# Two layers of attention and mixtures of experts on one core: the last head stage ahead of layer 1's first experts, and another order of the gathers

## The chip, the cores and the metric

The kernel runs on one core of a Trainium2 chip. The engines run side by side and wait for each other on semaphores: TensorE (PE: matmuls and transposes, its weight loads are PEld), VectorE (DVE), ScalarE (ACT), GpSimd (POOL, which here issues the indirect transfers) and SyncE (SP, which only issues transfers). The metric is the device time in microseconds (us); lower is better. The kernel before has a median of 1861.12 us over 3 runs (1859.26 to 1861.79).

## The reference

x has 8 batches of 1024 tokens of 128 features. Each of two layers normalises x, computes an attention s and a mixture of experts g from the normalised x, and adds s * silu(g) to x:

```python
xn = layernorm(x)                      # layer 0
s  = softmax(Q K^T / sqrt(128)) V      # per batch, from xn
g  = silu(moe0(xn))                    # 8 experts of width 128, the best 2 per token
x  = x + s * g
xn = layernorm(x)                      # layer 1
s  = groupnorm(sum over 8 heads of (Q K^T * decay)^T V)    # silu(rope(.)) for Q and K, silu for V
g  = silu(moe1(xn) + shared(xn))       # 32 experts of width 64, the best 4 per token
x  = x + s * g
```

Both mixtures pick experts per token from a router (a product with a small matrix, the largest k of each row). In layer 1 an expert has room for 4096 rows of (token, choice), in the reference's order of tokens, and drops what goes beyond.

## The kernel before

Data are held 128 tokens to a tile, a batch is 8 tiles. The batches are in two halves, 0 to 3 and 4 to 7 (PER = 4). ORDER (line 47) is the order of the stages on every engine, and each engine's block walks through it:

- ("A", batches): layer 0's attention, with its routing.
- ("M", (layer, half)): the experts' mixture. The rows of one half of the batches lie sorted by expert in DRAM (rows_in). A group is 4 tiles of 128 rows: SP loads it (xe), PE transposes it, multiplies it by gate and up, transposes the hidden values, multiplies by down; ACT and DVE copy, take the silu and scale; ACT's queue stores the answers (rows_out). Three buffers of xe and of ye. A half has 18 groups in layer 0 and 40 in layer 1. PE reads the expert numbers of four groups at a time (read_experts).
- ("L", b): the heads of batches b and b+1 in layer 1: the normalised x transposed (xT1, also stored to d_xT), router logits, and the shared expert, stored to d_z. If an R stage follows, its first chunk is projected in L (coming), and R begins warm; without that R projects its first chunk before anything else.
- ("R", batches): retention, layer 1's attention, in 8 chunks a batch: Q, K and V of one chunk are projected, rotated, transposed, multiplied, and a state is carried from chunk to chunk. TensorE is busy for most of it.

In every stage DVE and ACT do other work in steps: one step a group in M, four a chunk in R, four in an L. BESIDE (line 68) lists it in order, and what is left of a list is done at the stage's end (rest; in R at the end of the batch):

- ("G", l, b), the block end of batch b in layer l (back0, back1): ACT loads tx (x) and ts (s) in its first step and takes the silu of the gathered halves in the first and second; DVE multiplies and adds in its second and third (end_block). In layer 0, of 7 steps, the statistics and the root follow in the third and fourth, the norm in the fifth and sixth, and the stores of x and of the normalised x in the seventh. In layer 1, of 4 steps, the last one waits for y_ready and stores y.
- ("N", b, h), half a group norm of batch b: 5 steps.
- ("E", b), 3 steps, and ("K", b), 1 step: layer 1's routing of batch b (choose, index, weights) and the mask of its chosen experts.
- ("S", l, j), slots: the place in rows_in of each row of batch j, 3 steps in layer 1. At its end r_slot is raised, which POOL's scatters wait for.
- ("free", n): n steps with nothing.

RANKS_R, RANKS_M, ROW_R and STEPS_R say at which chunk or group the rankings (PE multiplies the mask by triangular ones, DVE copies and adds up), the row of expert numbers and the table (base of each expert) are made. The table of a half needs the rankings of its four batches, and the slots need the table.

TRANSFERS (line 51) is POOL's order. ("S", l, batches) scatters: 128 rows an instruction from sc to rows_in, 32 instructions a batch in layer 1, after its own load of sc, and after r_slot. ("G", l, batches) gathers: 128 rows an instruction from rows_out to yk, adding them up, 32 a batch in layer 1 and 16 in layer 0. The first gather of a half waits until all of that half's rows_out are stored; a gather in layer 0 waits until the block end two batches before has used yk; in layer 1 yk is filled from d_z first (z_of).

SP's queue is in ORDER's order too: at M its xe loads, after the waits for the scatters of that half; at L and R the loads of the transposed x for coming batches (transposed_in), and the stores of ret.

Of the kernel before, what the change touches and what calls it, by code (L numbers as in the profile page):

```python
# [44 lines left out]


ORDER = [("A", (0, 1, 2, 3, 4, 5)), ("M", (0, 0)), ("A", (6, 7)), ("L", 0), ("R", (0,)), ("L", 2), ("R", (1,)),
         ("M", (0, 1)), ("R", (2,)), ("L", 4), ("M", (1, 0)), ("L", 6), ("R", (3, 4)), ("M", (1, 1)), ("R", (5, 6, 7))]


TRANSFERS = [("S", 0, (0, 1, 2, 3)), ("G", 0, (0, 1, 2, 3)), ("S", 0, (4, 5, 6, 7)), ("S", 1, (0, 1, 2)), ("G", 0, (4, 5)),
             ("S", 1, (3,)), ("G", 0, (6, 7)), ("G", 1, (0,)), ("S", 1, (4, 5, 6, 7)),
             ("G", 1, (1, 2, 3, 4, 5, 6, 7))]

RANKS_R = {0: {5: 0, 6: 1}, 1: {0: 2, 1: 3}, 3: {0: 6, 1: 7}}
RANKS_M = {(1, 0): {4: 4, 12: 5}}
ROW_R = {0: (1, 0, 1), 1: (2, 1, 0), 3: (2, 1, 1)}


STEPS_R = {0: {(0, 0): ("table", 0, 1), (4, 3): ("mask", 1, 0), (5, 3): ("mask", 1, 1)},
           1: {(0, 3): ("mask", 1, 3), (1, 0): ("table", 1, 0)},
           3: {(0, 3): ("mask", 1, 7), (1, 0): ("table", 1, 1)}}

# [4 lines left out]
          ("L", 2): [("E", 2), ("K", 2)],  # L72
          ("R", 1): [("E", 3), *(("S", 1, j) for j in range(PER)), ("N", 0, 0), *free(2), ("N", 1, 1)],
          ("M", (0, 1)): [("N", 1, 0)],
          ("R", 2): [*free(12), ("G", 0, 4), ("G", 0, 5), ("N", 2, 1)],
          ("L", 4): [("E", 4), ("K", 4)],
          ("M", (1, 0)): [("E", 5), ("G", 0, 6), ("K", 5), ("G", 0, 7), ("N", 2, 0)],
          ("L", 6): [("E", 6), ("K", 6)],
          ("R", 3): [("E", 7), *(("S", 1, PER + j) for j in range(PER))],
          ("R", 4): [("N", 3, 1), ("N", 3, 0), ("G", 1, 0), *free(8), ("N", 4, 1)],  # L80
          ("M", (1, 1)): [("N", 4, 0), *free(16), ("G", 1, 1)],
          ("R", 5): [*free(1), ("G", 1, 2), *free(10), ("G", 1, 3), ("N", 5, 1)],
          ("R", 6): [("N", 5, 0), ("G", 1, 4), *free(6), ("G", 1, 5), ("N", 6, 1)],
          ("R", 7): [("N", 6, 0), ("G", 1, 6), *free(6), ("G", 1, 7), ("N", 7, 1)]}


def constants():
# [22 lines left out]
def two_layer_block(nc, a, out):  # L110
    ctx = ExitStack()
    with ctx:
# [509 lines left out]
        def _(act):  # L622
# [78 lines left out]
            def beside(kind, k):  # L701
                for what, *of in BESIDE.get((kind, k), ()):
                    if what == "G":
                        yield from back(*of)
                    elif what == "N":
                        yield from normed(*of)
                    elif what == "E":
                        yield from route(*of)
                    else:
                        yield from range({"free": of[0], "K": 1, "S": (1, 3)[of[0] % 2]}[what])  # L710

            def transposed_sb(b, h):
                act.wait_ge(xT_ps[0], 2 * b + h + 1)
# [256 lines left out]
        def _(dve):  # L970
# [219 lines left out]
            def beside(kind, k):  # L1190
                for what, *of in BESIDE.get((kind, k), ()):
# [4 lines left out]
                    elif what == "E":  # L1196
                        yield from route(*of)
                    elif what == "S":
                        yield from router_slots(*of)
                    elif what == "K":  # L1200
                        router_mask(1, *of)
                        yield
                    else:
                        yield from range(of[0])

# [109 lines left out]
            def mixture(key, at):  # L1315
# [11 lines left out]
                for n in range(first, end + 2):  # L1327
# [26 lines left out]
                    if n - first in RANKS_M.get(key, {}):  # L1354
                        router_ranks(1, RANKS_M[key][n - first])
                        router_values(1, RANKS_M[key][n - first])
                    step(work)
                rest(work)

# [149 lines left out]
        def _(pe):  # L1509
# [122 lines left out]
            def mixture(key):  # L1632
# [64 lines left out]
                for n in range(first, end + 3):  # L1697
# [10 lines left out]
                    if n - first in RANKS_M.get(key, {}):  # L1708
                        pe.wait_ge(r_got[1], RANKS_M[key][n - first])
                        ranks(1, RANKS_M[key][n - first])  # L1710

            def project(b, i, j):
                n = b * NT + i
# [232 lines left out]
```

## Time and profile before

| | us |
|---|---|
| median of 3 runs | 1861.12 |
| the profiled execution | 1863.47 |
| its span | 1861.6 |
| PE busy (matmuls) | 1642.8 (88%) |
| POOL busy | 1056.5 (57%) |
| DVE busy | 1111.1 (60%) |
| ACT busy | 961.9 (52%) |
| mean granted TensorE clock | 0.944 |

The profile shows one execution. A span is from its first to its last instruction. Busy shares are means over stages that have different limits; which wait ends last in a stage is seen in the rows below. In the rows, "[2.12 <-PE psum L1774]" is idle time of that engine just before the instruction, and what ended it. A line's number is that of the kernel's file.

### The profile page before, as it was taken

To read this page: it belongs to the slowest core of one execution; us is meant where nothing else is said; L and a number is where in the kernel's file an instruction comes from. 1 tells how busy PE (TensorE), PEld (TensorE's weight loads), DVE (VectorE), ACT (ScalarE), POOL (GpSimd) and SP (SyncE) were. 2 spreads that over 40 slices of the span, in tenths; PEclk is the share of its full clock that TensorE was granted. 3 is DMA by queue.
4 is the path that set the end of the run, shared out by engine and by line. 5 is a ranking of instruction groups with operands and counts; after the bars stand their busy time and mean duration, and the time that the engine had idled before them with its cause. 6 is when DMAs were issued, how large, how long until landed. Compare 5 with 4: busy or idle time off the path is not lost.

```text
span 1861.6 us, 33368 instructions
## 1 busy us (share of the span) xinstructions
PE 1642.8 (88%) x11440; PEld 1447.6 (78%) x11440; DVE 1111.1 (60%) x2756; ACT 961.9 (52%) x1685; POOL 1056.5 (57%) x918
## 2 busy tenths in 40 slices
PE   6999998998998898997977888999858789989977
PEld 4777777776887787887867877988848779989866
DVE  4555753554776796664747648856534465656635
ACT  3555552365663655355544545566534355656634
POOL 0000770187486058757770028777788888888860
PEclk9999998999998999998988999999979899999988
DMA  4433435636342112683446773212169964343430
GB/s 135 168 119 120 156 131 182 198 85 187 92 134 74 57 38 91 183 190 74 132 109 194 200 196 62 67 58 100 53 131 234 213 138 80 56 97 60 80 51 12
DMA packets 245841, 220.47 MB, mean 118 GB/s; under 512 B 20784, under 2 KB 215728, under 8 KB 245680
## 3 DMA queue, kind: packets, MB, share of 16 engines
q0 software_dynamic: 64128, 63.75, 16.8%
q1 hardware_dynamic: 95632, 87.47, 16.0%
q10 hardware_dynamic: 85920, 67.12, 11.4%
q8 instruction: 98, 1.61, 0.4%
q14 instruction: 63, 0.52, 0.1%
HBM read 102.38 MB, written 115.88 MB: 117 GB/s over the span
## 4 chain that ended last, share of the span: by engine, by line
PE 37%; POOL 34%; DVE 11%; issue 10%; DMA 4%; ACT 3%; ACTq 0%; SPq 0%; POOLq 0%; DVEq 0%
POOL yk L610 22%; POOL rows_in L569 10%; PE psum L1667 4%; PE psum L1563 4%; PE psum L1574 4%; PE psum L1748 3%; PE psum L1691 2%; PE psum L1625 2%; PE psum L1738 2%; PE psum L1656 2%; DMA xe<-rows_in 2%; PE psum L1774 1%; PE psum L1798 1%; PE psum L1767 1%; PE psum L1727 1%
## 5 line engine op out<-in xcount | busy, mean ns | idle before, releaser
L610 POOL DMA_INDIRECT yk<-rows_out,slots x384 | 586.9, 1528 | 222.4 <-issue 115.8
L569 POOL DMA_INDIRECT rows_in<-sc,slots x384 | 405.1, 1055 | 117.8 <-issue 88.4
L925 ACT ACTIVATE qT<-psum 128x512 f32<-128x512 f32 x256 | 139.8, 595 | 145.6 <-PE psum L1738 140.8
L1389 DVE TENSOR_TENSOR v<-psum,causal 128x512 f32<-128x512 f32 x128 | 87.4, 690 | 196.5 <-PE psum L1748 196.5
L817 ACT COPY xT<-psum 128x512 f32<-128x512 f32 x256 | 144.5, 593 | 99.8 <-PE psum L1729 93.5
L1738 PE MATMUL psum<-ident,xT 128*128 128x128 f32 x1024 | 139.8, 281 | 57.6 <-ACT qT L925 57.4
L1727 PE MATMUL psum<-w_hi,x_hi 128*128 128x512 f32 x384 | 170.6, 444 | 14.7 <-DVE ret L1402 6.6
L1738 PEld LDWEIGHTS psum<-ident,xT 128*128 128x128 f32 x1024 | 119.6, 144 | 73.3 <-issue 66.2
L1667 PE MATMUL psum<-gu,xeT 128*128 x928 | 162.4, 321 | 0.0
L776 ACT COPY xeT<-psum 128x512 f32<-128x512 f32 x116 | 67.9, 586 | 181.9 <-PE psum L1656 181.4
L1729 PE MATMUL psum<-w_hi,x_lo 128*128 128x512 f32 x384 | 153.0, 398 | 0.0
L1728 PE MATMUL psum<-w_lo,x_hi 128*128 128x512 f32 x384 | 152.2, 396 | 0.0
L1339 DVE TENSOR_TENSOR hm<-sg,psum 128x256 f32<-128x256 f32 (+1 forms) x116 | 58.4, 504 | 152.8 <-ACT sg L783 150.6
L1656 PE MATMUL psum<-ident,xe 128*128 128x128 f32 x464 | 79.1, 297 | 77.8 <-DMA xe<-rows_in 62.3
L564 POOL COPY sc<-wk 128x4 f32<-128x4 f32 x96 | 30.7, 320 | 205.8 <-DVE slots L1128 132.3
L1667 PEld LDWEIGHTS psum<-gu,xeT 128*128 128x128 f32 x928 | 138.8, 204 | 6.2
L1748 PE MATMUL psum<-qT 128*128 128x128 f32 x1024 | 142.1, 296 | 0.0
L1748 PEld LDWEIGHTS psum<-qT 128*128 128x128 f32 x1024 | 135.7, 208 | 1.4
L738 ACT COPY pT<-psum 128x512 f32<-128x512 f32 x128 | 68.8, 589 | 126.4 <-PE psum L1625 126.3
L1574 PEld LDWEIGHTS psum<-v,pT 128*128 128x128 f32 x1024 | 120.4, 192 | 12.1 <-issue 8.0
L1574 PE MATMUL psum<-v,pT 128*128 128x128 f32 x1024 | 125.9, 276 | 4.2 <-DVE ret L1249 3.9
L1563 PE MATMUL psum<-xT,qT 128*128 128x512 f32 x256 | 123.0, 605 | 2.3 <-DVE ye L1352 2.3
(182 smaller groups left out, 3420.4 us busy)
## 6 DMA issues: line engine op xcount, KB each, us to landing
xe<-rows_in SPq DMA_DIRECT2D x116, 264.0 KB
rows_out<-ye ACTq DMA_DIRECT2D x116, 256.0 KB, 3.2
rows_in<-gu SPq DMA_DIRECT2D x44, 480.0 KB
sc<-d_xn POOLq DMA_DIRECT2D x32, 256.0 KB, 3.6
rows_in<-sc,slots POOLq DMA_INDIRECT x384
yk<-rows_out,slots POOLq DMA_INDIRECT x384, 3.6
rows_in<-gu SPq DMA_DIRECT2D x11, 432.0 KB, 6.2
xa<-L_attn_X SPq DMA_DIRECT2D x8, 512.0 KB, 5.2
```

The costliest lines, as they stand in the source:

```text
L569: nc.gpsimd.indirect_dma_start(rows_in[layer][part_h], bass.IndirectOffsetOnAxis(ap=slots[layer][b][:, j:j + 1], axis=0), sc[at][:, t, :], ...
L610: nc.gpsimd.indirect_dma_start(back_place(layer, b)[:, t, :], None, rows_out[layer][part_of(b)], bass.IndirectOffsetOnAxis(ap=slots[layer] ...
L817: nc.scalar.copy(rp[j // 2][:, (j % 2) * BANK:(j % 2 + 1) * BANK], bank[j % 2]).then_inc(t_raw, 1)
L925: nc.scalar.activation(dst[:, h * BANK:(h + 1) * BANK], bank[2 + j % 2], ACT.Silu).then_inc(t_tT, 1)
L1563: ins = mm(bank[(g % 2) * 2 + h], columns(qT[b % 2], q), columns(xT[b % 2], h, BANK), start=True, stop=True)
L1574: ins = mm(bank[6][:, 0:D], columns(pT[g % 2], k), v0[b % 2][:, k, :], start=k == 0, stop=k == NT - 1)
L1667: ins = mm(columns(ps, t, 2 * f), columns(xeT[:, n % 2, :], t), weights[:, bass.ds(at, 2 * f)], start=True, stop=True)
L1727: mm(bank[j % 2], x_hi[:, n % 2, :], w1_hi[:, j // 2, half], start=True, stop=False)
L1728: mm(bank[j % 2], x_hi[:, n % 2, :], w1_lo[:, j // 2, half], start=False, stop=False)
L1729: mm(bank[j % 2], x_lo[:, n % 2, :], w1_hi[:, j // 2, half], start=False, stop=True).then_inc(t_proj, 1)
L1738: ins = transpose(columns(bank[2 + q_or_k], k), columns(rp[q_or_k], h * HB + k), ident[:])
L1748: ins = mm(columns(bank[product_bank[h]], k), columns(rQT, m), columns(rKT, m), start=True, stop=True)
```

## The change

Three of the tables change, and with them where a step is done:

- In ORDER the stages L4, M10, L6 become L4, L6, M10.
- In TRANSFERS the gathers of layer 0's batches 4 to 7 come in one go, ahead of the scatters of layer 1's batch 3; the scatters of batches 4 to 7 come next, and all eight gathers of layer 1 last.
- The rankings of batches 4 to 7, the table of the second half (new kind of step, "T") and its row (ROW_M) are all made in M10, and so are the masks, the routings of 6 and 7 and the slots of batches 4 to 7; R3 has none of it left. BESIDE is laid out anew from R2 on.

```diff
@@ -45,23 +45,22 @@
 ORDER = [("A", (0, 1, 2, 3, 4, 5)), ("M", (0, 0)), ("A", (6, 7)), ("L", 0), ("R", (0,)), ("L", 2), ("R", (1,)),
-         ("M", (0, 1)), ("R", (2,)), ("L", 4), ("M", (1, 0)), ("L", 6), ("R", (3, 4)), ("M", (1, 1)), ("R", (5, 6, 7))]
+         ("M", (0, 1)), ("R", (2,)), ("L", 4), ("L", 6), ("M", (1, 0)), ("R", (3, 4)), ("M", (1, 1)), ("R", (5, 6, 7))]
 
-TRANSFERS = [("S", 0, (0, 1, 2, 3)), ("G", 0, (0, 1, 2, 3)), ("S", 0, (4, 5, 6, 7)), ("S", 1, (0, 1, 2)), ("G", 0, (4, 5)),
-             ("S", 1, (3,)), ("G", 0, (6, 7)), ("G", 1, (0,)), ("S", 1, (4, 5, 6, 7)),
-             ("G", 1, (1, 2, 3, 4, 5, 6, 7))]
+TRANSFERS = [("S", 0, (0, 1, 2, 3)), ("G", 0, (0, 1, 2, 3)), ("S", 0, (4, 5, 6, 7)), ("S", 1, (0, 1, 2)),
+             ("G", 0, (4, 5, 6, 7)), ("S", 1, (3,)), ("S", 1, (4, 5, 6, 7)), ("G", 1, (0, 1, 2, 3, 4, 5, 6, 7))]
 
-RANKS_R = {0: {5: 0, 6: 1}, 1: {0: 2, 1: 3}, 3: {0: 6, 1: 7}}
-RANKS_M = {(1, 0): {4: 4, 12: 5}}
-ROW_R = {0: (1, 0, 1), 1: (2, 1, 0), 3: (2, 1, 1)}
+RANKS_R = {0: {5: 0, 6: 1}, 1: {0: 2, 1: 3}}
+RANKS_M = {(1, 0): {1: 4, 4: 5, 8: 6, 12: 7}}
+ROW_R = {0: (1, 0, 1), 1: (2, 1, 0)}
+ROW_M = {(1, 0): (16, 1, 1)}
 
 STEPS_R = {0: {(0, 0): ("table", 0, 1), (4, 3): ("mask", 1, 0), (5, 3): ("mask", 1, 1)},
-           1: {(0, 3): ("mask", 1, 3), (1, 0): ("table", 1, 0)},
-           3: {(0, 3): ("mask", 1, 7), (1, 0): ("table", 1, 1)}}
+           1: {(0, 3): ("mask", 1, 3), (1, 0): ("table", 1, 0)}}
 
@@ -72,16 +71,17 @@
-          ("R", 2): [*free(12), ("G", 0, 4), ("G", 0, 5), ("N", 2, 1)],
-          ("L", 4): [("E", 4), ("K", 4)],
-          ("M", (1, 0)): [("E", 5), ("G", 0, 6), ("K", 5), ("G", 0, 7), ("N", 2, 0)],
-          ("L", 6): [("E", 6), ("K", 6)],
-          ("R", 3): [("E", 7), *(("S", 1, PER + j) for j in range(PER))],
-          ("R", 4): [("N", 3, 1), ("N", 3, 0), ("G", 1, 0), *free(8), ("N", 4, 1)],
-          ("M", (1, 1)): [("N", 4, 0), *free(16), ("G", 1, 1)],
-          ("R", 5): [*free(1), ("G", 1, 2), *free(10), ("G", 1, 3), ("N", 5, 1)],
-          ("R", 6): [("N", 5, 0), ("G", 1, 4), *free(6), ("G", 1, 5), ("N", 6, 1)],
-          ("R", 7): [("N", 6, 0), ("G", 1, 6), *free(6), ("G", 1, 7), ("N", 7, 1)]}
+          ("R", 2): [*free(8), ("G", 0, 4), *free(2), ("G", 0, 5), ("G", 0, 6)],
+          ("L", 4): [("E", 4), ("G", 0, 7)],
+          ("L", 6): [("E", 5), ("K", 4)],
+          ("M", (1, 0)): [*free(1), ("K", 5), ("E", 6), ("K", 6), ("E", 7), ("K", 7), *free(3), ("T", 1), *free(3),
+                          *(("S", 1, PER + j) for j in range(PER)), ("N", 2, 1)],
+          ("R", 3): [("N", 2, 0), *free(14), ("N", 3, 1)],
+          ("R", 4): [("N", 3, 0), *free(14), ("N", 4, 1), *free(2), ("G", 1, 0)],
+          ("M", (1, 1)): [("N", 4, 0), *free(8), ("G", 1, 1), *free(14), ("G", 1, 2)],
+          ("R", 5): [*free(12), ("G", 1, 3), ("N", 5, 1), *free(6), ("G", 1, 4)],
+          ("R", 6): [("N", 5, 0), *free(8), ("G", 1, 5), *free(4), ("N", 6, 1)],
+          ("R", 7): [("N", 6, 0), ("G", 1, 6), *free(7), ("G", 1, 7), ("N", 7, 1)]}
...
@@ DVE, beside @@
+                    elif what == "T":
+                        router_table(1, *of)
+                        yield
...
@@ DVE, mixture @@
                         router_ranks(1, RANKS_M[key][n - first])
                         router_values(1, RANKS_M[key][n - first])
+                    if key in ROW_M and n - first == ROW_M[key][0]:
+                        router_row(*ROW_M[key][1:])
...
@@ PE, mixture @@
                         pe.wait_ge(r_got[1], RANKS_M[key][n - first])
                         ranks(1, RANKS_M[key][n - first])
+                    if key in ROW_M and n - first == ROW_M[key][0]:
+                        pe.wait_ge(r_got[1], max(RANKS_M[key].values()) + 1)
+                        expert_row(*ROW_M[key][1:])
+                if key in ROW_M:
+                    pe.wait_ge(r_tab[ROW_M[key][1]], ROW_M[key][2] + 1)
```

ACT's list of steps gets "T" as one empty step.

## Rows read from the trace of the kernel before

**Rows 1.** The page, chain of work that ended last, shares of the span.
```profile
PE 37%; POOL 34%; DVE 11%; issue 10%; DMA 4%; ACT 3%; ACTq 0%; SPq 0%; POOLq 0%; DVEq 0%
```

**Rows 2.** Stretches: length, busy us (instructions) of PE, PEld, DVE, ACT, POOL; clock, DMA, GB/s.
```profile
932.86:961.06 28.20, 21.73 (x96) 15.24 (x97) 11.20 (x43) 10.08 (x14) 23.02 (x18) 0.80 0.46 115
961.06:1095.56 134.50, 112.36 (x913) 107.84 (x913) 87.48 (x273) 67.36 (x136) 8.06 (x6) 0.93 0.69 185
1095.56:1125.86 30.30, 25.64 (x121) 18.21 (x122) 15.63 (x50) 13.47 (x22) 19.98 (x13) 0.89 0.67 178
1125.86:1344.70 218.84, 207.82 (x1517) 192.15 (x1515) 152.60 (x285) 129.21 (x223) 174.73 (x171) 0.97 0.24 66
1368.80:1503.15 134.35, 110.19 (x880) 106.70 (x881) 68.40 (x174) 58.01 (x127) 112.72 (x74) 0.92 0.96 217
...
961.06:1055.36 94.30, 73.44 (x568) 69.45 (x569) 63.88 (x211) 47.54 (x91) 8.06 (x6) 0.90 0.67 179
...
1062.74:1087.43 24.69, 24.69 (x222) 24.49 (x221) 14.64 (x41) 13.36 (x30) 0.00 (x0) 1.00 0.82 216
```

**Rows 3.** Timeline of PE: start, us, instruction; starts of R2, M10 and M11.
```profile
810.97 0.47 PE L1727 MATMUL psum<-w_hi,x_hi 128*128 128x512 f32 x1 [1.99 <-DVE x_lo L1365]
...
961.06 1.09 PE L1656 MATMUL psum<-ident,xe 128*128 128x128 f32 x4 [2.79 <-issue]
...
1368.83 1.11 PE L1656 MATMUL psum<-ident,xe 128*128 128x128 f32 x4 [24.13 <-DMA xe<-rows_in]
```

**Rows 4.** Timeline of POOL: first scatter of batch 4, next gather, last gather.
```profile
1170.69 1.85 POOL L569 DMA_INDIRECT rows_in<-sc,slots  x1 [0.28 <-POOL sc L564]
...
1364.55 1.61 POOL L610 DMA_INDIRECT yk<-rows_out,slots  x1 [0.30 <-issue]
...
1803.57 1.55 POOL L610 DMA_INDIRECT yk<-rows_out,slots  x1 [0.30 <-issue]
```

**Rows 5.** Timeline of DVE in R2: the last operation of chunks 1 to 5.
```profile
841.31 0.35 DVE L1402 TENSOR_SCALAR ret<-psum,undecay 128x128 f32<-128x128 f32 x1 [2.12 <-PE psum L1774]
...
854.48 0.35 DVE L1402 TENSOR_SCALAR ret<-psum,undecay 128x128 f32<-128x128 f32 x1 [2.12 <-PE psum L1774]
...
877.17 0.32 DVE L1402 TENSOR_SCALAR ret<-psum,undecay 128x128 f32<-128x128 f32 x1
...
893.24 0.35 DVE L1402 TENSOR_SCALAR ret<-psum,undecay 128x128 f32<-128x128 f32 x1
...
911.15 0.35 DVE L1402 TENSOR_SCALAR ret<-psum,undecay 128x128 f32<-128x128 f32 x1
```

**Rows 6.** Timelines of DVE and ACT: the waits of batch 4's block end.
```profile
871.37 0.69 DVE L1149 TENSOR_TENSOR yk<-yk,ts 128x512 f32<-128x512 f32 x1 [6.73 <-DMA ts<-d_s]
...
877.28 0.30 ACT L625 ACTIVATE std<-mv,eps 128x8 f32<-128x8 f32 x1 [9.34 <-DVE mv L986]
```

**Rows 7.** Timelines of DVE and ACT: ends of chunks in R6 and R7, a late gather.
```profile
1631.27 0.35 DVE L1402 TENSOR_SCALAR ret<-psum,undecay 128x128 f32<-128x128 f32 x1
...
1652.53 0.35 DVE L1402 TENSOR_SCALAR ret<-psum,undecay 128x128 f32<-128x128 f32 x1
...
1662.94 0.35 DVE L1402 TENSOR_SCALAR ret<-psum,undecay 128x128 f32<-128x128 f32 x1 [2.00 <-PE psum L1774]
...
1784.89 0.35 DVE L1402 TENSOR_SCALAR ret<-psum,undecay 128x128 f32<-128x128 f32 x1 [2.12 <-PE psum L1774]
...
1799.53 0.63 ACT L637 ACTIVATE yk<-yk 128x512 f32<-128x512 f32 x1 [16.66 <-DMA yk<-rows_out,slots]
...
1814.68 0.35 DVE L1402 TENSOR_SCALAR ret<-psum,undecay 128x128 f32<-128x128 f32 x1 [0.86 <-PE psum L1774]
```

**Rows 8.** DVE: two groups of M10 around a mask, and a slot operation (R3).
```profile
1001.01 0.42 DVE L1339 TENSOR_TENSOR hm<-sg,psum 128x256 f32<-128x256 f32 x1 [1.30 <-ACT sg L783]
...
1007.78 0.42 DVE L1339 TENSOR_TENSOR hm<-sg,psum 128x256 f32<-128x256 f32 x1 [3.38 <-ACT sg L783]
...
L1122 DVE TENSOR_TENSOR pick<-pick,val 128x1024 f32<-128x1024 f32 x4 | 4.9, 1224 | 0.1
```

More of the change, by code:

```diff
@@ L709, in beside @@
                     else:
-                        yield from range({"free": of[0], "K": 1, "S": (1, 3)[of[0] % 2]}[what])
+                        yield from range({"free": of[0], "K": 1, "T": 1, "S": (1, 3)[of[0] % 2]}[what])
             def transposed_sb(b, h):
```

## The prediction

> **What bounds the kernel now.** I read the chain of waits first. It names TensorE (PE) for 37% and GpSimd (POOL) for 34% [rows 1]: neither is the bound everywhere, so each stage has to be read by itself. I name the stages by ORDER: A, M00, A, L0, R0, L2, R1, M01 and R2 end at 932.86 us; then come L4, M10, L6, R3 with R4, M11, and R5 to R7. The table of stretches [rows 2] has PE busy 207.8 us of 218.8 in R3 with R4: retention is TensorE's. M10 is not: its first 26 groups take 94.3 us, 3.63 each, and ten plain ones later 24.69 us, 2.47 each, with PE busy throughout. What differs is the work that VectorE (DVE) does beside the first ones. Then the waits of PE [rows 3]: 24.13 us ahead of M11, for rows that the scatters of batches 4 to 7 have not delivered, and 2.8 or 2.0 us where a stage begins cold. Last POOL's order [rows 4]: behind the gather of batch 0 of layer 1 stand the scatters, from 1170.7, and from 1364.55 the gathers of batches 1 to 7, the last one issued at 1803.57. ACT waits 16.66 us in R7 for a late gather [rows 7].
>
> **What the change does, by the profiled execution's own time (span 1861.6).** Up to the start of R2 (811 us) the order is the same. From there stage by stage.
>
> *R2: +16.5 us.* A plain chunk of retention takes 13.2 us (854.48 less 841.31 [rows 5]). The block end of batch 4 starts at the first of a chunk's four steps, so ACT issues the loads of tx and ts and takes all four steps in that one chunk: DVE waits 6.73 us for ts, and ACT 9.34 us for DVE [rows 6]. The chunk takes 22.7 and the next 16.1, together +12.4. The block end of batch 5 starts at a chunk's last step, so its loads land behind other work; its second chunk takes 17.9, +4.7. After the change 8 free steps stand ahead of batch 4 (a first step again, same cost); batch 5 comes at step 17, the second of its chunk, and batch 6 at step 24, a first step. A second step costs what layer 1's batch 4 costs in R6, 21.3+10.4 against 26.4, +5.3 [rows 7], and then the +4.7 for root and norm. A first step costs 12.4. That is 12.4+10+12.4 = 34.8 where 17.1 stood: +17.7. A norm half leaves R2: about -1.2, an estimate, as part of it was hidden. Bounds: +5, if all three come to be hidden as batch 5 is now, and +24.
>
> *L4, L6: +7 us.* Now L4 takes 28.2 and L6 30.3 us, 58.5 together [rows 2]. After the change L6 has no projection in it, so each takes 25.4, which is L4 less the 2.79 us ahead of M10 [rows 3]. But batch 7's block end gets only one of L4's steps; the rest of it is done at L4's end, and L6's first copies stand behind it on ACT and DVE, and so do L6's logits on PE. ACT issues the loads some 2 us before PE ends L4; ts lands about 6 us on (as DVE's wait in R2 says); then come four multiply-adds, the statistics, the root and eight norms, about 8 us, an estimate from DVE's row of 1.22 us for 1024 elements [rows 8] and its like for 512. PE waits 12 us. 25.4+12+25.4+2.8 = 65.6. Bounds +2 and +12. SP now puts L6's transposed load ahead of M10's first xe loads; L6's 25 us hide that.
>
> *M10: +13 us.* It gives up the block ends of batches 6 and 7, one routing, one mask and one norm half. It takes four rankings with their values (2.5 us each of DVE), three masks (2.0), two routings (4), the table (2.4), four slot computations (three operations on 1024 elements at 1.22, the rest 1.2: 4.9 each [rows 8]) and a norm half (5); all but the 1.22 are estimates, 0.4 for 256 elements and 0.2 for a small one. That is 10+6+8+2.4+19.6+5 = 51 us of DVE in 34 of the 40 groups. A plain group has DVE busy 1.46 of 2.47 us, so 1.0 us a group is free. From below: only what a step has over that 1.0 is paid, some 27 us, where 94.3-26x2.47 = 30 are paid now: -3. From above: now 63.9-26x1.46 = 26 us of added work cost 30 us, so 51 would cost 59: +29. I take +13, between them, by the nearest single step: a mask, 2.0 us of work, now makes its group 6.77 us long (1007.78 less 1001.01 [rows 8]), 4.3 over a plain one, since a late DVE also lays bare PE's read of the next four groups' experts; most of the new steps are smaller than that one. PE's waits on r_got cost nothing: DVE is a group behind it.
>
> *The scatters and gathers beside that.* Slots of batch 4 are ready after 20 of M10's 40 steps, at about 1095. Four batches take 1364.5-1170.7 = 194 us [rows 4], to 1289. Then the gathers of batches 0 to 7: seven took 1805-1364.6 = 441, eight 503, to 1792, landed by 1797. POOL's last gather ends only some 10 us earlier than now. What the row shows of transfers: the scatters bring R3 with R4 to a DMA share of 0.24, M10's plain groups have 0.82, M11 under gathers 0.96 at 3.36 us a group [rows 2]. The Trainium skill (DMA: Bandwidth & Descriptors, Issuing engines are not separate DMA queues) says that transfers of all issuing engines run on the same 16 DMA engines and interleave. By that rule M10's last 20 groups would be slowed by the scatters; by the row of R3 alone they would not be. My +13 takes no such cost; rival (b) does.
>
> *R3, R4: -2.5 us.* Now 218.8. R3 begins cold: 2.0 us idle [rows 3], and 841.31-810.97 = 30.3 for two chunks as in R2; then five at 13.2 and a batch's last at about 12 (estimate), and 2 for the norm half of batch 2: 112, what R3 takes now with a warm start but with two rankings, a table row and four slot computations. R4 loses one norm half, 2 us or more (estimates). Bounds -8 and +3.
>
> *The wait ahead of M11: -21.3 us.* The scatters end at 1289, M11 starts at about 1383: 24.1 become a plain 2.8. I find nothing that takes its place.
>
> *M11: +3 us.* It took 134.35 us under the gathers of batches 1 and 2; it gets those of 1, 2 and a part of 3 beside it, and one more block end (batch 2). Bounds 0 and +8: both its block ends come only some 5 us after their gathers have landed.
>
> *R5 to R7: -10 us.* Block end 2 leaves a second step of R5: -5.3. Block end 3 gets a first step, where ACT waits for y_ready alone: +6 (3 to 9). Block end 4 moves from a second step to a last: -5.3. Block end 5 from a last to a second: +5.3. Block end 6 stays. Block end 7 waits for its gather: its chunk takes 29.8 us where a plain one takes 13.2 [rows 7]: -16.6; it comes one step later, a first step: +6. The gather has landed at 1797 and is wanted at about 1810.
>
> *Sum.* 16.5+7+13-2.5-21.3+3-9.9 = +5.8; I round to +5.5. The profiled execution took 1863.47 us around its span of 1861.6, 2.35 above the median of the runs, 1861.12. With the change: span 1867.1, execution 1869.0, median **1866.6**.
>
> **The rivals.**
> (a) *M10 hides the routing*, 0.29. For it: 34 groups with 1 us free each, and the two block ends with their loads go out. Against it: the group of 6.77 us. M10 -3 to +2 instead of +13, and R2 some 3 less: 1866.6-14-3, 1848 to 1855, taken at 1852, faster than before. It is decided at M10: under 137 us this rival holds.
> (b) *Scatters and xe loads crowd the DMA engines in M10*, 0.14. 0.82+0.24 is above 1. Groups 20 to 39 run at M11's 3.36 us, and the late gathers carry over: +27 in M10, 1880. Against it: scatters have fewer bytes than gathers.
> (c) *The stalls only change place*, 0.20. The 21.3+16.6 that go meet R2, L6 and M10 in the lower half of their bounds: within 0.2%, about 1861.
> (d) *The gathers still end last*: a floor under (a), no case of its own. Were PE 13 us earlier, R7 would wait for batch 7's gather and end no sooner than 1848.
>
> **How the numbers follow.** The forecast has 0.37, (a) 0.29, (b) 0.14, (c) 0.20. What a measurement here can tell from no change is 0.2%, 3.7 us. Faster: (a) and a tail of 0.02 of the forecast, 0.31. Same: (c), 0.20. Slower: the rest, 0.49. The range goes from the floor of (d) to (b), 1850 to 1882; the forecast's own is 1860 to 1874.
>
> **What would show it.** In the changed kernel's trace: M11 starting at about 1383 with no wait over 4 us for xe; R2 some 16 us longer, with two or three waits of DVE for ts<-d_s near 6 us; 10 to 13 us of idle PE between L4's last matmul and L6's logits; M10 at 142 to 152 us with DVE busy about 105; the first scatter of batch 4 at about 1095; no wait of ACT for a gather in R7. Wrong if M10 takes under 137 or over 158 us, or if R7 still waits for a gather.

## The result: about 22 us faster, where a slightly slower kernel was forecast

The changed kernel takes 1838.45 us (median of 4 runs, 1834.79 to 1840.59); the kernel before, run beside it, 1860.19. The ratio is 0.989, with a 95% interval of 0.987 to 0.991. The prediction had 1866.6, with 1850 as its low end. The profiled execution took 1840.0 us around a span of 1838.2; before had 1863.47 around 1861.6. So the span fell by 23.4 us.

The table of stretches of the changed kernel, cut at its own stages (columns as in [rows 2]): R2; L4 with L6; M10; R3 with R4; the wait ahead of M11; M11; R5 to R7.

```profile
814.39:949.50 135.11, 109.49 (x752) 100.01 (x753) 75.09 (x174) 72.33 (x122) 98.86 (x81) 0.91 0.53 121
949.50:1014.05 64.55, 42.75 (x192) 30.28 (x193) 26.96 (x110) 21.62 (x31) 22.62 (x28) 0.78 0.45 156
1014.05:1146.10 132.05, 110.56 (x948) 103.95 (x948) 104.78 (x308) 62.35 (x129) 48.55 (x53) 0.98 0.67 180
1146.10:1360.95 214.85, 208.41 (x1504) 191.63 (x1504) 132.02 (x212) 134.16 (x232) 171.47 (x156) 0.98 0.28 70
1360.95:1363.32 2.37, 0.00 (x0) 0.03 (x1) 1.32 (x3) 0.00 (x0) 1.86 (x2) 1.00 0.77 184
1363.32:1496.45 133.13, 108.21 (x881) 103.60 (x881) 70.22 (x178) 59.05 (x129) 111.82 (x73) 0.95 0.99 227
1496.45:1838.20 341.75, 313.88 (x2256) 287.67 (x2256) 206.30 (x331) 202.98 (x352) 249.56 (x149) 0.97 0.34 62
```

Against before, each stage beside what was forecast for it:

| stage | before | after | measured | forecast |
|---|---|---|---|---|
| up to R2's first projection | 810.97 | 814.39 | +3.4 | 0 |
| R2 | 121.9 | 135.1 | +13.2 | +16.5 |
| L4, L6 and the cold start behind them | 58.5 | 64.55 | +6.05 | +7 |
| M10 | 134.5 | 132.05 | -2.5 | **+13** |
| R3 with R4 | 218.8 | 214.85 | -4.0 | -2.5 |
| wait ahead of M11 | 24.1 | 2.4 | -21.7 | -21.3 |
| M11 | 134.35 | 133.1 | -1.2 | +3 |
| R5 to R7 | 358.45 | 341.75 | -16.7 | -10 |

The rows add up to -23.4. The first is no effect of the change: nothing is changed up to there, and the profiles of the variants below, with the same code up to there, reach that matmul anywhere from 807.5 to 817.3. So a few us between two single profiles can be chance. M10 alone holds 15.5 of the 29 us between forecast and result.

PE's timeline of the changed kernel has the waits that stand behind the table: batch 4's and batch 6's block ends in R2, L6's logits behind batch 7's, and the starts of M10 and M11. The last of these was 24.13 us in [rows 3].

```profile
870.23 1.94 PE L1749 MATMUL psum<-ident,xT 128*128 128x128 f32 x8 [8.78 <-ACT qT L925]
...
940.64 1.94 PE L1749 MATMUL psum<-ident,xT 128*128 128x128 f32 x8 [9.80 <-ACT qT L925]
...
986.81 3.62 PE L1801 MATMUL psum<-wr,hT 128*128 128x32 f32 x16 [11.19 <-ACT hT L855]
...
1014.05 1.09 PE L1661 MATMUL psum<-ident,xe 128*128 128x128 f32 x4 [2.72 <-issue]
...
1363.32 0.63 PE L1661 MATMUL psum<-ident,xe 128*128 128x128 f32 x4 [2.37 <-issue]
```

POOL's timeline, the answer to [rows 4]: the first scatter of batch 4, the first gather of layer 1, the last gather.

```profile
1085.47 1.04 POOL L569 DMA_INDIRECT rows_in<-sc,slots  x1 [0.28 <-POOL sc L564]
...
1281.16 1.80 POOL L610 DMA_INDIRECT yk<-rows_out,slots  x1 [3.65 <-DMA yk<-d_z]
...
1788.31 1.55 POOL L610 DMA_INDIRECT yk<-rows_out,slots  x1 [0.30 <-issue]
```

The scatters began 9.5 us ahead of the forecast's 1095, the last gather was issued 4 us ahead of its 1792. Behind that last gather ACT still waits in R7 (its timeline), 3.54 us where it was 16.66 in [rows 7]:

```profile
1787.47 0.62 ACT L637 ACTIVATE yk<-yk 128x512 f32<-128x512 f32 x1
1791.63 0.63 ACT L637 ACTIVATE yk<-yk 128x512 f32<-128x512 f32 x1 [3.54 <-DMA yk<-rows_out,slots]
```

So in this execution the changed kernel's end hangs on the gathers. The chain of work that ended last enters POOL's queue at 1085.0, when the slots of batch 4 are ready, about halfway through M10, and stays in it to the last gather at 1788: POOL waits there for nothing longer than the 3.65 us ahead of the first gather. The chain's shares, to set beside [rows 1]:

```profile
PE 39%; POOL 33%; DVE 10%; issue 9%; DMA 4%; ACT 3%; ACTq 0%; SPq 0%; POOLq 0%; DVEq 0%
```

The span is three pieces: 1281.16 to the first gather, 507.15 from there to the last, 49.9 behind it. TensorE's own path ends almost with it: the wait is only 3.5 us, and the profiles of five of the variants below have no wait for a gather in R7 at all. This is what decides the experiments on the order below. By this chain, a saving moves the end most surely if it lies ahead of 1085.

### The profile page after: what moved, and what is told of

Read it like the earlier page. It is cut to its first block, busy times and chain, and to the rows that moved or that the text cites. A ratio compares the mean times of both kernels' runs of the same rounds, so it can differ in the third digit from the quotient of the medians.

```text
span 1838.2 us, 33367 instructions
## 1 busy us (share of the span) xinstructions
PE 1636.3 (89%) x11440; PEld 1438.0 (78%) x11440; DVE 1109.0 (60%) x2756; ACT 963.0 (52%) x1685; POOL 1054.6 (57%) x918
## 3 DMA queue, kind: packets, MB, share of 16 engines
q1 hardware_dynamic: 95632, 87.47, 16.2%
## 4 chain that ended last, share of the span: by engine, by line
PE 39%; POOL 33%; DVE 10%; issue 9%; DMA 4%; ACT 3%; ACTq 0%; SPq 0%; POOLq 0%; DVEq 0%
POOL yk L610 23%; POOL rows_in L569 9%; PE psum L1579 5%; PE psum L1568 5%; PE psum L1672 4%; PE psum L1759 3%; PE psum L1630 2%; PE psum L1809 2%; PE psum L1749 2%; DMA ts<-d_s 2%; PE psum L1696 2%; PE psum L1770 1%; PE psum L1661 1%; PE psum L1738 1%; PE psum L1785 1%
## 5 line engine op out<-in xcount | busy, mean ns | idle before, releaser
L569 POOL DMA_INDIRECT rows_in<-sc,slots x384 | 399.5, 1040 | 117.3 <-issue 88.4
L1672 PEld LDWEIGHTS psum<-gu,xeT 128*128 128x128 f32 x928 | 135.1, 198 | 6.3
L1785 PE MATMUL psum<-pT,v 128*128 128x128 f32 x1024 | 124.8, 275 | 0.0
```

The lines of the kernel that those rows point to most:

```text
L569: nc.gpsimd.indirect_dma_start(rows_in[layer][part_h], bass.IndirectOffsetOnAxis(ap=slots[layer][b][:, j:j + 1], axis=0), sc[at][:, t, :], ...
L1672: ins = mm(columns(ps, t, 2 * f), columns(xeT[:, n % 2, :], t), weights[:, bass.ds(at, 2 * f)], start=True, stop=True)
L1785: ins = mm(bank[7][:, 0:D], columns(rA, m), columns(rV[n % 2], m), start=(i == 0 and m == 0), stop=m == H - 1)
```

## Experiments on M10: what does a step of DVE cost there?

The forecast took +13 for M10. Two theories of its price, and a third:
- **A**: a group can take about 1.0 us of DVE free of charge (the lower bound of the forecast), and only what is over it is paid.
- **B**: a late DVE also lays bare PE's read of the next experts, so a step that makes DVE late costs more than its own work (what the forecast leant on).
- **C**: DVE isn't what sets these groups at all, and added work costs nothing or nearly.

M10 is measured here between the first and the last product hm on DVE (39 periods; plain ones take 2.44): 125.07 us before, 123.67 after. Five variants below leave M10 and the scatters beside it as in the changed kernel; with it, these six profiles have 122.66 to 125.60 us. So a difference in M10 under some 3 us can't be told from none.

**The slots of batches 4 to 7 back in R3.** This takes away the largest part of what M10 was given, and at the same time asks what those slots buy.

```diff
-  ("M", (1, 0)): [..., ("T", 1), *free(3), *(("S", 1, PER + j) for j in range(PER)), ("N", 2, 1)],
-  ("R", 3): [("N", 2, 0), *free(14), ("N", 3, 1)],
+  ("M", (1, 0)): [..., ("T", 1), *free(15), ("N", 2, 1)],
+  ("R", 3): [("N", 2, 0), *(("S", 1, PER + j) for j in range(PER)), *free(2), ("N", 3, 1)],
```

> The changed kernel with one part undone: the slots of batches 4 to 7 are made in R3 again (steps 5 to 16), not in M10. Theory: what pays in the change is that the scatters of batches 4 to 7 start in M10; POOL needs about 188 us for them and 503 us for the eight gathers behind them, and the block ends wait for these. M10 gets some 7 us shorter (12 groups of 3.05 us instead of 2.45), the first scatter of batch 4 moves from 1093 to about 1168 us, the gather of batch 0 ends near 1430, and R4, where its block end stands, waits about 80 to 90 us for it: near 1925 us in all. Rival: the order of the stages and the alignment of the block ends make the gain, and the scatters only have to be done by M11: then 1840 to 1855 us.

Measured: 1926.17 us, 1.036 of before [1.034, 1.039]. M10 is 7.55 us shorter (116.12), for some 19.6 us of DVE work that left it: 12 of those 19.6 had been free. The twelve groups that had the slots account for 7.0 of it (31.2 us where they had 38.3). The rest is POOL's, in its and ACT's timelines:

```profile
1181.61 0.19 POOL L564 COPY sc<-wk 128x4 f32<-128x4 f32 x1 [199.36 <-DVE wk L1135]
...
1377.62 1.62 POOL L610 DMA_INDIRECT yk<-rows_out,slots  x1 [3.77 <-DMA yk<-d_z]
```

```profile
1431.86 0.63 ACT L637 ACTIVATE yk<-yk 128x512 f32<-128x512 f32 x1 [85.26 <-DMA yk<-rows_out,slots]
```

POOL stands 199 us waiting for slots (107 in the changed kernel), the first gather comes 96.5 us later, and the median is 87.7 us longer. The 7.5 us that four slot computations cost in M10 are the best bargain of the change.

**Eight further operations of 1.22 us (a subtraction of pick from itself, whose result nobody uses), spread over eight groups without a slot operation.**

```diff
+EXTRA = {k: 1 for k in (10, 11, 12, 14, 15, 35, 36, 37)}
...
+                    if layer:
+                        for _ in range(EXTRA.get(n - first, 0) if key == (1, 0) else 0):
+                            link(tt(pick..., pick..., pick..., ALU.subtract))
```

> The changed kernel with 8 more DVE operations on 128x1024 (1.22 us each, 9.8 us together) in M10, one in each of eight plain groups (10, 11, 12, 14, 15, 35, 36, 37). Theory A, only what a step has over its group's free 1.0 us is paid: M10 132 to 135 us, +2. Theory B, which my forecast leaned on, each us of DVE beside the experts costs about one: M10 +10 to +11, 142 to 143 us. The total follows M10.

**The same eight, in two lumps of four.**

```diff
-EXTRA = {k: 1 for k in (10, 11, 12, 14, 15, 35, 36, 37)}
+EXTRA = {k: 4 for k in (15, 36)}
```

> The same eight DVE operations in M10 of the changed kernel, but in two lumps of four (4.9 us) in the plain groups 15 and 36. Theory A: each lump is 3.9 us over the free 1.0, +8 together, up to +13 if PE's read of the next experts comes to be laid bare in them. Theory B: +10 to +11, the same as spread. So A asks for a difference of 6 us or more between this run and the spread one, B for none.

Measured: spread, 1841.72 us and M10 125.74, +2.1 for 9.8 us of work; in lumps, 1840.3 us and M10 129.41, +5.7. Against before the medians' ratios are 0.992 [0.990, 0.995] and 0.992 [0.989, 0.995], so the totals don't tell the two apart; M10 by itself does. Spread, the work is nearly free, as A has it (+2.1 is within what profiles differ by anyway), and B, which wanted 10 to 11, falls. One of the eight groups, 12, isn't light, since it holds the ranking of batch 7: its period went from 4.02 to 5.24 us, the whole of the added operation. The lumps cost less than A's 8 to 13, since the groups behind catch up. DVE's timeline of the kernel with lumps, products around the first:

```profile
1066.02 0.42 DVE L1343 TENSOR_TENSOR hm<-sg,psum 128x256 f32<-128x256 f32 x1 [0.67 <-ACT sg L784]
...
1067.33 4.99 DVE L1366 TENSOR_TENSOR pick<-pick 128x1024 f32<-128x1024 f32 x4
...
1072.43 0.42 DVE L1343 TENSOR_TENSOR hm<-sg,psum 128x256 f32<-128x256 f32 x1
...
1074.01 0.40 DVE L1343 TENSOR_TENSOR hm<-sg,psum 128x256 f32<-128x256 f32 x1
```

The group takes 6.41 us, 3.97 over a plain one for 4.99 of work, and the next only 1.58, 0.86 less than a plain one: DVE waits for nothing in it, PE and ACT had worked ahead. (The same group of the changed kernel takes 2.95, so by that measure the lump costs 3.46.) No expert read is laid bare: over the whole stage PE waits 0.8 us on its own issue.

**One operation of 0.69 us on each of the twelve slot groups**, which by A have no free time left.

```diff
+EXTRA = {k: 1 for k in range(17, 29)}
...
+                            link(tt(scratch[:, 0:512], scratch[:, 0:512], scratch[:, 0:512], ALU.subtract))
```

> The changed kernel with one more DVE operation on 128x512 (0.69 us) in each of the 12 groups of M10 that have a slot step (17 to 28), 8.3 us together. These groups take 3.05 us now, 0.6 over a plain one, so theory A has no free time left in them: M10 +7 to +8. Theory B: +8 to +10. Rival C: DMA (xe loads under the scatters) and not DVE paces these groups: +0 to +3.

Measured: 1847.61 us (1840.52 to 1848.34), 0.994 [0.992, 0.996]; M10 130.7, +7.0 for 8.3 us of work. The twelve groups alone take 45.74 us, where the six profiles without the added work have 37.0 to 39.0. C is out. Together with the spread run this is the price list of arithmetic in this M10: nothing that shows while a group has room, nearly one for one beyond.

**The kernel before, with its two rankings moved away from its block ends.** If B's exposed reads were real in before, taking them away should shorten it.

```diff
-RANKS_M = {(1, 0): {4: 4, 12: 5}}
+RANKS_M = {(1, 0): {1: 4, 7: 5}}
-  ("M", (1, 0)): [("E", 5), ("G", 0, 6), ("K", 5), ("G", 0, 7), ("N", 2, 0)],
+  ("M", (1, 0)): [("E", 5), ("K", 5), ("G", 0, 6), *free(1), ("G", 0, 7), ("N", 2, 0)],
```

> The kernel before, with the work beside M10 set apart in time and none taken away: mask 5 moves ahead of block end 6, one free step is put between the two block ends, the rankings come in groups 1 and 7, where no block-end arithmetic stands, instead of 4 and 12. Theory A (only what a step has over the free 1.0 us of its group is paid, and steps that fall together are what costs): the long groups of 7.8, 6.8 and 6.2 us go, M10 128 to 130 us instead of 134.5; the total gains no more than 3 us, since PE then waits longer ahead of M11 for the scatters, which start when they did less some us. Theory B (each us of DVE beside M10 costs one): M10 stays at 134.5.

Measured: 1855.96 us (10 runs), 0.998 [0.996, 1.000]. M10 takes 126.4 us between its products where before has 125.07, and 135.8 as a stage where before has 134.5. That is a miss for A, which asked for 128 to 130 here, and taken literally it is B's outcome. PE's waits in M10, first of before, then of this kernel (us in total, times, longest; both from 961 to 1095):

```profile
PE psum L1656 <- DMA xe<-rows_in: 10.8, 9, 3.9
PE psum L1656 <- issue: 9.3, 4, 2.9
```

```profile
PE psum L1656 <- DMA xe<-rows_in: 16.9, 15, 2.4
```

```profile
DVE yk L1149 <- DMA ts<-d_s: 6.4, 2, 3.4
```

One of before's four is the stage's cold start at 961.06, which this kernel has too (2.62 us at 960.36, just outside the window). The three others, the reads laid bare, 6.5 us together, are gone, and yet M10 isn't shorter: DVE now waits 6.4 us for ts (last fence), which the rankings had covered, and PE 6.1 us more for xe. So M10's length in before didn't hang on these reads alone. Whether the new waits took their place, or they were only a symptom of time lost elsewhere, this run can't say.

**Four loads and four stores of 512 KB put into M10 of the changed kernel**, on ACT's queue, with no arithmetic. Are a block end's transfers what made before's M10 long (theory D), or are they nearly free (E)?

```diff
+  if key == (1, 0) and n - first in (3, 12):
+      r = (3, 12).index(n - first)
+      ...
+      act.dma_start(flat(tx), d_x1[r]).then_inc(more_in, 16)
+      act.dma_start(flat(ts), d_s[r]).then_inc(more_in, 16)
+  if key == (1, 0) and n - first in (9, 18):
+      ...
+      act.dma_start(d_more[0], flat(tx)).then_inc(more_out, 16)
+      act.dma_start(d_more[1], flat(ts)).then_inc(more_out, 16)
```

> The changed kernel with the transfers of two block ends put into M10 and none of their arithmetic: on ACT's queue two loads of 512 KB (into tx and ts) in groups 3 and 12, two stores of 512 KB in groups 9 and 18. It asks why two block ends cost the kernel before some 30 us of M10 for 26 us of VectorE work while 51 us of routing work cost 28. Theory D (their transfers delay xe and PE waits for DMA): M10, 123.7 us from its first to its last gate product, gets 4 to 9 us longer. Rival E (their arithmetic comes in lumps beside it and ACT's root and silu are behind; the transfers are free): +0 to 2 us.

Measured: 1835.89 us, 0.988 [0.986, 0.990], no longer than without. Over M10 the DMA share rose from 0.67 to 0.72:

```profile
1007.96:1144.70 136.74, 113.49 (x948) 106.80 (x948) 104.84 (x308) 62.30 (x129) 49.53 (x56) 0.95 0.72 207
```

M10 is 4.7 us longer between its products (128.36). By that number D, which asked for 4 to 9, would hold. But 3.3 of it lies in the last two periods, with this wait of PE:

```profile
1135.93 0.66 PE L1677 MATMUL psum<-ident,xe 128*128 128x128 f32 x4 [2.12 <-DMA xe<-rows_in]
```

The last of the added stores was issued at 1073, and the added wait for them stands behind M10's last product. So no run shows that these 3.3 us have to do with the transfers. Ahead of these two periods M10 takes 119.93 us, where the six profiles without the transfers have 117.09 to 119.79 (the changed kernel 118.52); PE's waits for xe are 14.0 us in all as without (14.2). Where they run, the transfers cost 1.4 us or nothing. D isn't borne out there; what lengthened the end of the stage stays open.

## Experiments on POOL's order

**Batch 0 of layer 1 gathered ahead of the scatters of batches 4 to 7**, the place it had before.

```diff
-              ("G", 0, (4, 5, 6, 7)), ("S", 1, (3,)), ("S", 1, (4, 5, 6, 7)), ("G", 1, (0, 1, 2, 3, 4, 5, 6, 7))]
+              ("G", 0, (4, 5, 6, 7)), ("S", 1, (3,)), ("G", 1, (0,)), ("S", 1, (4, 5, 6, 7)), ("G", 1, (1, 2, 3, 4, 5, 6, 7))]
```

> The changed kernel with one part of POOL's order undone: the gather of batch 0 of layer 1 stands ahead of the scatters of batches 4 to 7 again. Theory (POOL's chain decides): the gather waits for the end of M10, near 1146, takes 64 us, the scatters then run from about 1215 to 1405 and M11 starts near 1410 instead of 1363, +45; the seven gathers behind end about 1850, where R7, moved by 45, wants the last at about 1832: 10 to 20 more. 1885 to 1905 us in all. Rival (POOL's order is free as long as it is never idle): within 5 us of 1838.

Measured: 1897.39 us, 1.020 [1.018, 1.023], 59 us over the changed kernel. PE's timeline has it in one row, at the start of M11:

```profile
1410.93 1.12 PE L1661 MATMUL psum<-ident,xe 128*128 128x128 f32 x4 [56.50 <-DMA xe<-rows_in]
```

The gather can't begin before M10's last rows are stored (about 1150), while the scatters are ready at 1085: put first, it makes them wait for it. With this gather in its old place, all the rest of the change is a loss.

**Layer 0's gathers in two parts with the scatter of batch 3 between them**, as before.

```diff
-              ("G", 0, (4, 5, 6, 7)), ("S", 1, (3,)), ...
+              ("G", 0, (4, 5)), ("S", 1, (3,)), ("G", 0, (6, 7)), ...
```

> The changed kernel with the other part of POOL's order undone: the scatters of layer 1's batch 3 stand between the gathers of batches 4, 5 and those of 6, 7 of layer 0, as before the change. Theory: the scatters take 48 us, the gather of batch 6 ends near 950 instead of 898, and its block end in R2, which asks for it at 927, waits about 20 us; all behind moves: 1855 to 1863 us. Rival (hidden, as it was before the change): within 4 us of 1838.

Measured: 1855.94 us (10 runs), 0.998 [0.996, 1.000]. ACT waits 16.15 us for batch 6 in R2, and 6.81 for its other half:

```profile
936.57 0.63 ACT L637 ACTIVATE yk<-yk 128x512 f32<-128x512 f32 x1 [16.15 <-DMA yk<-rows_out,slots]
```

With batch 6's block end in R2, "in one go" is worth 17 us: R2 takes 152.1 us where the changed kernel has 135.1. So the early slots and both parts of POOL's order need each other. The order of the stages was not undone by itself; what it is worth alone no run shows.

## Experiments on where a block end starts

**R2's three block ends one step earlier in their chunks** (steps 7, 15 and 23, the last of a chunk, where batches 4 and 6 had a first and batch 5 a second one).

```diff
-  ("R", 2): [*free(8), ("G", 0, 4), *free(2), ("G", 0, 5), ("G", 0, 6)],
+  ("R", 2): [*free(7), ("G", 0, 4), *free(1), ("G", 0, 5), *free(1), ("G", 0, 6)],
```

> The changed kernel with the three block ends of R2 each started at a chunk's last step (7, 15 and 23 instead of 8, 17 and 24), so that the loads of tx and ts land behind the next chunk's work. Theory: R2 loses the waits for ts and for the root, 34.8 us of extra chunk time become 3 times 5 to 6: R2 about 118 to 122 us instead of 135, the total 13 to 17 us down, 1822 to 1826. Rival (the waits only move, to the gathers or to the norm): R2 130 us or more.

Measured: 1823.36 us, 0.981 [0.979, 0.984], 15 us under the changed kernel. DVE's waits for ts<-d_s over the whole span (us in total, times, longest), first of the changed kernel, then of this one:

```profile
DVE yk L1149 <- DMA ts<-d_s: 23.7, 6, 5.7
```

```profile
DVE yk L1149 <- DMA ts<-d_s: 7.5, 3, 5.0
```

R2's own share, 15.8 us in three waits, is gone altogether, and R2 takes 116.5 us where it took 135.1, a little less than expected. The waits that go, 16.2 us in all, are of the size of the 15 us by which the medians differ; the two profiled executions are 21 us apart.

**Batch 7's block end ahead of the routing in L4.**

```diff
-  ("L", 4): [("E", 4), ("G", 0, 7)],
+  ("L", 4): [("G", 0, 7), ("E", 4)],
```

> The changed kernel with block end 7 ahead of the routing of batch 4 in L4, so that its loads start at L4's first step and not at its last. Theory: PE's wait for L6's first copies (11.2 us) was the loads of tx and ts and falls to 5 to 7 us, what is left being the routing of batch 4 that now stands at L4's end (4 us of DVE) and the norm; L4 itself gets 1 to 3 us longer by DVE's wait for ts: the total 2 to 5 us down, 1833 to 1836. Rival (L4 only swaps one wait for another): within 2 us of 1838.

Measured: 1842.05 us, 0.990 [0.987, 0.992], no gain. PE's wait of 11.19 us ahead of the logits became three, of 5.96, 2.32 and 2.59; L4 and L6 take 63.4 us where they took 64.55. The stages have only some 21 us of PE each and one of them holds a whole block end: whichever goes last, the other stage's first products wait for it.

**Layer 1's late block ends moved to the last step of a chunk** (batches 0, 3, 5, 6 and 7).

```diff
-  ("R", 4): [..., *free(2), ("G", 1, 0)],
-  ("R", 5): [*free(12), ("G", 1, 3), ("N", 5, 1), *free(6), ("G", 1, 4)],
-  ("R", 6): [("N", 5, 0), *free(8), ("G", 1, 5), *free(4), ("N", 6, 1)],
-  ("R", 7): [("N", 6, 0), ("G", 1, 6), *free(7), ("G", 1, 7), ("N", 7, 1)]}
+  ("R", 4): [..., *free(3), ("G", 1, 0)],
+  ("R", 5): [*free(11), ("G", 1, 3), *free(4), ("N", 5, 1), *free(3), ("G", 1, 4)],
+  ("R", 6): [("N", 5, 0), *free(10), ("G", 1, 5), *free(2), ("N", 6, 1)],
+  ("R", 7): [("N", 6, 0), *free(2), ("G", 1, 6), *free(8), ("G", 1, 7), ("N", 7, 1)]}
```

> The changed kernel with layer 1's block ends 0, 3, 5 and 6 started at a chunk's last step (R4 step 27, R5 11, R6 15, R7 7) instead of steps 26, 12, 13 and 5, and block end 7 at step 19 instead of 16; block end 4 stands on such a step already. Theory: a start at a last step costs 0 to 2 us, at another 3 to 6: R4 to R7 lose 6 to 10 us, 1828 to 1832. Rival (layer 1's loads are mostly hidden, as block end 5, second step, seems to be in the changed kernel's R6): 0 to 3 us.

Measured: 1826.87 us, 0.983 [0.981, 0.985], 11.6 us under the changed kernel. Of the 14.8 us between the profiled executions, 7.8 lie behind the last gather: the end follows it in 42.1 us instead of 49.9. The last gather is issued 503.1 us after the first (507.15), which is within what this stretch varies by without a cause in the tables (499 to 507), and the first one comes 3.0 us earlier.

**All three together.**

> All three moves together: R2's block ends at last steps, block end 7 ahead of batch 4's routing in L4, layer 1's block ends at last steps. Theory (they add up, since POOL's chain starts earlier by what R2 and L4 save, so its last gather does not come to bound R7): 1823 less 3 less 8, 1810 to 1815 us. Rival: POOL's last gather becomes the end and stops the sum at about 1820.

Measured: 1810.69 us (1809.24 to 1815.02), 0.975 [0.972, 0.977]. It is the fastest kernel here, 2.5% under before and 27.8 us under the changed one, which is what the first and third give (15.1+11.6); the middle one adds nothing. Its page has

```profile
PE 35%; POOL 35%; DVE 12%; issue 10%; DMA 4%; ACT 3%; ACTq 0%; SPq 0%; POOLq 0%; DVEq 0%
```

for the chain, and its span is again three pieces: the first gather at 1263.26, 503.07 to the last one at 1766.33, 42.2 behind it. By this trace, time saved from here on is worth something where it brings the slots of batch 4, and with them the first gather, forward, or shortens the 42 us behind the last one. Both have been seen: R2's move alone brought the first gather 22 us forward (to 1259.1) and the end 21, and the move of layer 1's block ends took 7.8 us off the piece behind the last gather.

## Why the prediction was wrong

**The step that failed** is M10: "I take +13, between them, by the nearest single step: a mask". The stage was measured at -2.5, and the lower bound that the same paragraph worked out, -3, was the right sum. That bound counts a step only for what it has over the group's 1.0 us of free time, some 27 us; M10's products of the changed kernel are 28.5 us over 39 plain periods (123.67-95.2). The work itself did come: DVE was busy 104.8 us in the stage, as forecast. The row that I took as a price was no price. The mask's group took 6.77 us in [rows 8] and 3.25 in the changed kernel, 0.8 over a plain one, with DVE busy without a gap (its timeline):

```profile
1037.99 0.42 DVE L1342 TENSOR_TENSOR hm<-sg,psum 128x256 f32<-128x256 f32 x1
1038.33 0.41 DVE L1348 COPY hT<-psum 64x256 f32<-64x256 f32 x1
1038.66 0.67 DVE L1355 TENSOR_TENSOR ye<-psum,wrow 128x512 f32<-128x512 f32 x1
1039.26 1.21 DVE L1048 TENSOR_TENSOR hot<-iota,tif 128x1024 bf16<-128x1024 f32 x1
1040.50 0.42 DVE L1065 TENSOR_TENSOR hot<-hot 128x512 bf16<-128x512 bf16 x1
1040.96 0.29 DVE L1066 TENSOR_TENSOR mask_h<-hot 128x256 bf16<-128x256 bf16 x1
1041.17 0.16 DVE L1336 COPY wrow<-xe 128x4 f32<-128x4 f32 x1
1041.24 0.41 DVE L1342 TENSOR_TENSOR hm<-sg,psum 128x256 f32<-128x256 f32 x1
```

The 6.77 us in before held something else. Its row in [rows 8] said so: DVE waited 3.38 us there for ACT. PE's timeline of before has, inside that very group, the wait behind it:

```profile
1004.53 1.08 PE L1656 MATMUL psum<-ident,xe 128*128 128x128 f32 x4 [2.86 <-issue]
```

A step whose end is preceded by a wait of its engine can't be read as that step's cost. I had also read the upper bound (26 us of work cost 30) as a rate. The changed kernel doesn't follow it: between its products some 45 us of added work, an estimate (102.2 busy less 39 times 1.46), cost 28.5. The two block ends that left M10 cost more than their arithmetic; why stays open, below.

**The rivals.** (a), M10 hides the routing, is what happened, by its own test of M10 under 137 us. Its time of 1852 was too high, since it kept my other terms, two of which were off (M11 by 4 us, R5 to R7 by 7). (b), crowding, did not come: M10's groups 20 to 39, with the scatters beside them and half of the slots in them, took 57.94 us from the first of their products to the last, 3.05 a period and not 3.36. The run with batch 0's gather first has no scatter beside these groups, and they take 55.30 us there, against 56.09 to 58.25 in the six profiles with scatters: the crowding is worth 1 to 3 us at most. The Trainium skill (DMA: Bandwidth & Descriptors, Issuing engines are not separate DMA queues) has all engines' transfers on the same 16 DMA engines. The trace agrees in so far as M10's share rises with ACT's added transfers (0.67 to 0.72 with 4 MB more); a price it doesn't give, and what these runs show of one is small. (c) did not come either. (d) was right as a mechanism: the gathers do end last, with ACT's 3.54 us as the sign, and I had counted on no such wait. Its floor of 1848, from which the range took its low end, was 10 us too high: the last gather came 4 us earlier than I had it, and the end follows it by 49.9 us and not 56.

**R5 to R7: -16.7, not -10.** I had charged +6 for batch 7's block end on a first step. The last batch has less to wait for than the others: tx is loaded for it, but no ts (line 671 of the changed kernel, `if b + 1 < B`), and its steps have no wait for y_ready and no store. Its chunk in the changed kernel has the length of a plain one, 13.2 us, in DVE's timeline:

```profile
1776.42 0.35 DVE L1407 TENSOR_SCALAR ret<-psum,undecay 128x128 f32<-128x128 f32 x1 [2.12 <-PE psum L1785]
...
1789.60 0.35 DVE L1407 TENSOR_SCALAR ret<-psum,undecay 128x128 f32<-128x128 f32 x1 [2.12 <-PE psum L1785]
```

with only the following one at 16.2, +3. And batch 5's, moved from a last to a second step, took 17.7 and 8.8 us for two chunks, 26.5, which is two plain ones, and not the 5.3 more that I had. That all of the -16.7 is explained by these isn't shown: the tail also moved with the gathers.

**What was right.** R2, +13.2 against +16.5, by the mechanism named: DVE's timeline has three waits for ts, of 4.65 to 5.57 us.

```profile
861.76 0.69 DVE L1149 TENSOR_TENSOR yk<-yk,ts 128x512 f32<-128x512 f32 x1 [5.55 <-DMA ts<-d_s]
...
899.74 0.69 DVE L1149 TENSOR_TENSOR yk<-yk,ts 128x512 f32<-128x512 f32 x1 [4.65 <-DMA ts<-d_s]
...
932.37 0.69 DVE L1149 TENSOR_TENSOR yk<-yk,ts 128x512 f32<-128x512 f32 x1 [5.57 <-DMA ts<-d_s]
```

That their place in the chunk is the cause is shown: starting at the last step takes 15 us off the kernel and R2's waits for ts away. L4 and L6: PE idle 11.19 us where 12 were forecast. The wait ahead of M11 went, -21.7 against -21.3. Of POOL's times the lengths were right: 191.5 us for the scatters where I had 194, and 507 for eight batches of gathers where I had 503. The first scatter came 9.5 us earlier than I had it, and so the first gather 8 us ahead of the 1289 forecast.

**What stays open.** Why two block ends cost before's M10 some 30 us for 26 us of DVE's work, when the free time of its groups should have taken much of it: the waits for ts, hidden behind rankings, PE's two bare reads of 2.9 us and the switches of ACT's function tables beside SiLU are candidates. One more stands in the traces: the mixture's own products (transposes, gate and up, down) kept PE busy 125.8 us in before's M10 and 120.4 in the changed one, at a granted clock of 0.94 against 1.00; behind the bare read at 1004.53 the next gate and up products took 1.92 us where 1.06 is usual. As for the tables, before's M10 has eight loads of 1.28 us on ACT, the changed one six. The one run that took the reads away gained nothing in M10 and missed what A asked of it, transfers alone cost at most 1.4 us where they ran, and no run separated the rest. So the price list of M10 is shown for added arithmetic, not for a block end.

## What to carry to other kernels

Side work on an engine that isn't the bound of a stage costs what each step has over the free time of its own period, so spread it: 9.8 us in eight groups cost 2.1 here, hardly more than nothing, and 8.3 us on full groups 7.0. That is arithmetic alone; work with loads, stores and waits of its own, as before's block ends, can cost more. Where one engine works off a serial queue that both the middle and the end of the kernel wait for, put what feeds that queue as early as it will go, and put the queue's order right with it; 7.5 us in M10 bought 88 here, and the wrong order cost 59. Start a helper's loads at the last step of a period, so that the period's own work covers their landing; and before you take a group's length for a price, look whether an engine waited in it.

## What the runs showed of the chip

- Eight further transfers of 512 KB in a stage with a DMA share of 0.67 cost at most 1.4 us up to the stage's last two periods; 3.3 us more at its end are unexplained. M11 ran at a share of 0.99 and 227 GB/s, in 133.1 us, no longer than before at 0.96 and 217 [rows 2].
- POOL issues an indirect scatter of 128 rows in 0.98 us (median; single ones up to 2.25), and a gather that adds in 1.55 us (up to 2.32), one after the other with 0.30 between. Eight batches of 32 gathers in one go took 499 to 507 us in all eleven kernels here that have them so, whose ends differ by 120.
- Four DVE operations in a row, 4.99 us, made their group 3.97 us longer than a plain one, and 0.86 of that came back in the next group: a pipeline over PE, ACT and DVE gives part of a lump back.
